# A copy moved from ScalarE to GpSimd, and four groups of column pieces divided evenly between ScalarE and VectorE, in a spectral layer followed by two convolutions

## The chip, the cores and the metric

The kernel runs on all 8 cores of one Trainium2 chip. Each core makes 2 of the 16 images and nothing is exchanged between cores. The metric is device time in microseconds (us) of the slowest core. Engines: PE is TensorE (matmul), DVE is VectorE, ACT is ScalarE, POOL is GpSimd, SP is SyncE, which here only issues DMAs.

## The reference, cut to what matters

```python
# layer 0: x is 16 x 64 x 128 x 128, w1 is 64 x 64 x 20 x 20
x_ht = dht_2d(x)
out_ht = zeros; out_ht[:, :, :20, :20] = compl_mul2d(x_ht[:, :, :20, :20], w1)
y = dht_2d(out_ht) / (H * W)
y = gaussian_smoothing_4d(y)          # radius 4, over images, channels, rows, columns
mask = (abs(fftfreq(128)) <= 0.25)    # on the columns: 33 to 95 are zero
x = y * mask
# layer 1
out = bn0(x); out = conv3x3(out, w1); out = prelu1(bn1(out))
out = conv3x3(out, w2); out = bn2(out) + x
out = prelu2(out)
```

Columns 33 to 95 of the input of layer 1 are zero, so far enough inside them each output row holds one value repeated. Both convolutions are computed only for the columns outside, and the middle is filled by a copy.

## The kernel before, in words

**First half of the program (lines 466 to 810).** The images that a core needs, with the smoothing's neighbours, come in over DMA; TensorE turns them into 20 x 20 modes per channel, mixes the channels, and makes the smoothed rows of layer 0. The change does not touch it.

**The groups.** The two convolutions run over pairs of columns. The pairs that are computed for one image are cut into 9 groups (`G = 9`) of 4 pairs; group n = 9b + g is group g of image b, n = 0 to 17. Group 4 of each image (n = 4 and 13) holds the seam between right and left columns and writes 3 pairs. The 8 steps around a group, each on its own engine and each a function of the program:

- PE `lift_rows` (L1175) and `turn_z` (L1151): the first convolution's rows of group n + 4, and a transposition for group n + 5.
- ACT `neg_lift` (L589) and `zt_evac` (L580): read those two out of PSUM.
- DVE `prelu1` (L847) and `pair_sums` (L855), POOL `transform` (L386, L388): the activated rows of group n + 4 and, from them, the four transformed rows `v_f`. A ring of 3 groups.
- ACT `hi` (L618, L620): rounds `v_f` of group n + 3 to `v_hi`. DVE `lo` (L862): the remainder, `v_lo`, of group n + 2. Both are kept in a ring of 12 column pairs, with one place more, index `VS = 12`, that repeats the ring's column 0. PE reads 4 pairs at a time and the same one pair further on, so a group with n % 3 == 2 reads index 12. `hi` writes the high part's repetition itself (L620); the low part's is `repeat_lo` (L612), an ACT copy of 128x256 once in three groups: in group steps 1, 4, 7, 10 and 13, for the groups 3, 6, 9, 12 and 15.
- PE `conv2` (L1189, L1214): part 0, the products of `m12`, 6 matmuls and 6 more a pair further on; then, behind lift and transposition, part 1. The second six of part 0 wait for the next group's `v_lo`, and where g % 3 == 2 for `v_lo_repeated`.
- ACT `step` (L629): reads part 0 out of PSUM into `m12`. POOL `sums_and_differences` (L396, L397): `pq`.
- DVE `sum2` (L880) and `final_sum` (L890): `y3`, the finished columns.
- `columns`: writes `y3` to the output buffer `obuf` in pieces. There are four pieces to a group (half of the rows, column parity), and eight short ones where g is 4. `SCATTERED_BY_ACT` gives 3 of the 4 to ACT (L595) and `SCATTERED_BY_DVE` 1 to DVE (L916); from `EVEN_FROM` on it is two and two.

**Order.** Every engine's order is written out by hand: its `step` for group n runs the parts named above in a fixed order, and semaphores hold it back. In ACT's step: `m12` of n, `neg` of n + 4, `zt` of n + 5, the `fill`s of the table `FILL_AT` (L605, copies of 128x928 into the middle columns, steps 10 to 16), `columns` of n - 1, `repeat_lo` of n + 2, `hi` of n + 3. In DVE's: `lo` of n + 2, `prelu1` of n + 4, `columns` of n - 1, `sum2` of n, `pair_sums` of n + 4, `final_sum` of n. In POOL's: `pq` of n, `transform` of n + 4, and behind it, at n = 9 and 12, a subtraction of 126x512 (L308).

**The second image.** While the groups of image 0 run, PE also makes the inverse transform and the first convolution of image 1 (L1105, L1139). In the groups of image 1 it has none of that, and ACT has the fills. Image 0 is stored by SP as its fills end; image 1 is stored at the very end, by SP and ACT, when both engines' `columns` of n = 17 are done.

Of the kernel before, what the change touches and what calls it, by code (L numbers as in the profile page):

```python
# [5 lines left out]
ACT = mybir.ActivationFunctionType  # L6
ALU = mybir.AluOpType
F32 = mybir.dt.float32
# [5 lines left out]
B = IMAGES // CORES  # L14
# [61 lines left out]
G = 9  # L76
# [6 lines left out]
LA = 4  # L83
# [11 lines left out]
VS = 12  # L95
# [11 lines left out]

SCATTERED_BY_ACT, SCATTERED_BY_DVE = ((0, 0), (0, 1), (1, 0)), ((1, 1),)
SCATTERED_LAST_BY_ACT, SCATTERED_LAST_BY_DVE = ((0, 0), (0, 1)), ((1, 0), (1, 1))
EVEN_FROM = B * G - 4  # L110


FILL_AT = {10: ((0, 0),), 11: ((0, 1),), 12: ((0, 2),), 13: ((0, 3),), 14: ((1, 0), (1, 1)), 15: ((1, 2),), 16: ((1, 3),)}
# [13 lines left out]
def conv_seq_kernel(nc, x, wmix, wconv, pcol, prow, fwd, f2tab, cblur, ytab, lift, rowfun, ident, out):  # L127
    with ExitStack() as ctx:
        def sem(name):
            return ctx.enter_context(nc.semaphore(name))  # L130

        def sb(name, shape, dt=F32, stack=ctx):
            return stack.enter_context(nc.sbuf_tensor(name, shape, dt))
# [55 lines left out]
        v_lo = sb("v_lo", [128, VS + 2, 4, N // 2], F32R)  # L189
# [68 lines left out]
        v_lo_ready = sem("v_lo_ready")  # L258
# [11 lines left out]
        v_lo_repeated = sem("v_lo_repeated")  # L270
# [39 lines left out]
        def column_pieces(n, pieces):  # L310

            b, g = n // G, n % G
            e = 4 * g + 1
            for e0, ne in [(e, 4)] if g != 4 else [(e, 1), (e + 2, 2)]:
                w0 = 2 * e0 + 92 if e0 < EPAD else 2 * (e0 - EPAD - 1)
                q = (e0 - e) * N
                for half, par in pieces:
                    src = y3[par * C:(par + 1) * C, n % 2, q:q + ne * N].rearrange(
                        "p (e h) -> p e h", e=ne)[:, :, half * 64:half * 64 + 64]
                    dst = obuf[half * C:(half + 1) * C, b, :, w0 + par:w0 + par + 2 * ne - 1:2]  # L320
                    yield dst.rearrange("p h e -> p e h"), src, SIGN2[par * C:(par + 1) * C]
# [49 lines left out]
        def _(pool):  # L371
# [7 lines left out]
            def transform(j):  # L379


                pool.wait_ge(act_ready, j + 1)
                if j >= AR:
                    pool.wait_ge(v_lo_ready, j - AR + 1)
                a, v = act_f[:, j % AR], v_f[:, j % AR]
                pool.tensor_tensor(v[:, :, 0:4:3, :], a[:, :, 0:N].rearrange("p e (h s) -> p e s h", s=2),  # L386
                                   a[:, :, 2:2 + N].rearrange("p e (h s) -> p e s h", s=2), ALU.subtract)
                pool.tensor_tensor(v[:, :, 2, :], a[:, :, 2:2 + N:2], a[:, :, 1:1 + N:2],  # L388
                                   ALU.subtract).then_inc(v_ready, 1)

            def sums_and_differences(g):

                pool.wait_ge(m12_out, g + 1)
                if g > 0:
                    pool.wait_ge(y2_ready, g)
                pool.tensor_tensor(pq[:, :, 0], m12[:, :, 0], m12[:, :, 1], ALU.add)  # L396
                pool.tensor_tensor(pq[:, :, 1], m12[:, :, 0], m12[:, :, 1], ALU.subtract).then_inc(pq_ready, 1)  # L397
# [53 lines left out]
            def yt_rest(t):  # L451

                pool.wait_ge(yt_hi_ready, 3 * (B - 1) + t + 1)
                pool.wait_ge(v_ready, done)
                yt_second_part(pool, t).then_inc(yt_lo_by_pool, 1)
                pool.wait_ge(yt_lo_by_pool, t)

            for j in range(LA, B * G + LA):
                sums_and_differences(j - LA)
                if j < B * G:  # L460
                    transform(j)
                done = min(j + 1, B * G)
                if j in POOL_YT_AT:
                    yt_rest(POOL_YT_AT[j])

        @block.scalar
        def _(act):
# [10 lines left out]
            for n in range(NX):  # L478
                if n >= 2:

                    act.wait_ge(x_used, n - 1)
                for part, _, landed in x_pieces(n):
                    act.wait_ge(*landed)
                    act.activation(x_hi[:, n % 2, part], ring[:, n % XR, part], ACT.Copy).then_inc(x_hi_ready, 1)  # L484
                if n > 0:
                    take_rows(n - 1)
# [85 lines left out]
            def zt_evac(b, j):  # L572
                act.wait_ge(zt_full, G * b + j + 1)
                if j % G == 4:

                    act.activation(zt[:, 0:192], bank[0:3 * NP, TURN_BANK, 0:192], ACT.Copy)
                    act.activation(zt[:, 192:320], bank[0:3 * NP, TURN_BANK, 192:320], ACT.Copy, scale=0.0)
                    last = act.activation(zt[:, 320:512], bank[0:3 * NP, TURN_BANK, 320:512], ACT.Copy)
                else:
                    last = act.activation(zt[:, :], bank[0:3 * NP, TURN_BANK, :], ACT.Copy)  # L580
                last.then_inc(zt_out, 1)

            def yt_split(b, t):
                act.wait_ge(yt_out, 3 * b + t + 1)
                act.activation(yt_hi[:, 4 * t:4 * t + 4, :], yt[:, 4 * t:4 * t + 4, :], ACT.Copy).then_inc(yt_hi_ready, 1)

            def neg_lift(b, j):
                act.wait_ge(z1_full, G * b + j + 1)
                act.activation(neg1[:, :], bank[:, Z1_BANK, :], ACT.Relu, scale=-1.0).then_inc(neg1_ready, 1)  # L589

            def columns(n):

                act.wait_ge(y3_ready, n + 1)
                for dst, src, sign in column_pieces(n, SCATTERED_LAST_BY_ACT if n >= EVEN_FROM else SCATTERED_BY_ACT):
                    last = act.activation(dst, src, ACT.Copy, scale=sign)  # L595
                last.then_inc(cols_out[0], 1)

            def fill(b, part):


                if (b, part) == (0, 0):
                    for written in cols_out:
                        act.wait_ge(written, G)
                rows = slice(part * C // FILL, (part + 1) * C // FILL)
                act.activation(obuf[:, b, rows, MID0:MID1], obuf[:, 0, rows, MID0 - 1:MID0].to_broadcast(  # L605
                    [128, C // FILL, MID1 - MID0]), ACT.Copy).then_inc(last_mid_ready if b else mid_ready, 1)

            def repeat_lo(n):


                act.wait_ge(v_lo_ready, n + 1)
                act.activation(v_lo[:, VS], v_lo[:, 0].bitcast(F32), ACT.Copy).then_inc(v_lo_repeated, 1)  # L612

            def hi(b, j):
                act.wait_ge(v_ready, G * b + j + 1)
                act.wait_ge(v1_ready, G * b + j + 1)
                at = 4 * (j % 3)
                last = act.activation(v_hi[:, at:at + 4], v_f[:, (G * b + j) % AR], ACT.Copy)  # L618
                if j % 3 == 0:
                    last = act.activation(v_hi[:, VS], v_f[:, (G * b + j) % AR, 0], ACT.Copy)  # L620
                last.then_inc(v_hi_ready, 1)

            def step(b, g, more):
                if g >= 0:
                    act.wait_ge(m12_full, G * b + g + 1)
                    if G * b + g > 0:

                        act.wait_ge(pq_ready, G * b + g)
                    act.activation(m12[:, :, :, :], bank[:, B_BANK, :].rearrange("p (e s h) -> p e s h", e=4, s=2),  # L629
                                   ACT.Copy).then_inc(m12_out, 1)  # L630
                if g + LA < more:
                    neg_lift(b, g + LA)
                if g + LA + 1 < more:
                    zt_evac(b, g + LA + 1)
                for image, part in FILL_AT.get(G * b + g, ()):
                    fill(image, part)
                if G * b + g > 0 and g >= 0:
                    columns(G * b + g - 1)
                if g > 0 and (g + 2) % 3 == 0 and g + 2 < more:
                    repeat_lo(G * b + g + 2)  # L640
                if 0 <= g + HI < more:
                    if g >= 0:

                        act.wait_ge(conv_full, G * b + g + 1)
                        if G * b + g == 0:
                            act.wait_ge(kept, 1)
                    hi(b, g + HI)
                if g == 0:
                    yt_split(b, TURN_Y_AT[0])
                elif g in TURN_Y_AT and more > G:  # L650
                    yt_split(b + 1, TURN_Y_AT[g])
# [35 lines left out]
        def _(dve):  # L687
# [223 lines left out]
            def columns(b, g):  # L911

                n = G * b + g
                dve.wait_ge(y3_ready, n + 1 + (n == B * G - 1))
                for dst, src, sign in column_pieces(n, SCATTERED_LAST_BY_DVE if n >= EVEN_FROM else SCATTERED_BY_DVE):
                    last = dve.tensor_scalar(dst, src, sign, None, ALU.mult)  # L916
# [473 lines left out]
```

## Time and profile before

| | |
|---|---|
| median of 3 runs (lowest to highest) | 338.52 us (338.19 to 340.49) |
| profiled execution: its own time | 338.85 us |
| span of its slowest core, which is profiled (all cores: 334.4 to 337.1) | 337.1 us |
| PE busy | 292.8 us, 87% |
| DVE busy | 236.5 us, 70% |
| ACT busy | 218.1 us, 65% |
| POOL busy | 99.0 us, 29% |
| HBM read and written | 50.87 MB and 8.39 MB |

The span is the time from the first to the last instruction of one core; the execution's own time is 1.75 us more. In a view by time, a row gives the start in us from the span's start, the busy time in us, engine, line, operation, the tensors written and read with their sizes, how many instructions the row joins, and in brackets how long the engine sat idle before it and which instruction released it. The busy shares are means over stages of different kinds: input and modes up to some 150 us, the mixing and the first convolution's start up to some 205 us, the groups of image 0 up to 276 us, those of image 1 up to 320 us, and the last stores.

### The profile page before, as it was taken

To read this page: it belongs to the slowest core of one execution; us is meant where nothing else is said; L and a number is where in the kernel's file an instruction comes from. 1 tells how busy PE (TensorE), PEld (TensorE's weight loads), DVE (VectorE), ACT (ScalarE), POOL (GpSimd) and SP (SyncE) were. 2 spreads that over 40 slices of the span, in tenths; PEclk is the share of its full clock that TensorE was granted. 3 is DMA by queue.
4 is the path that set the end of the run, shared out by engine and by line. 5 is a ranking of instruction groups with operands and counts; after the bars stand their busy time and mean duration, and the time that the engine had idled before them with its cause. 6 is when DMAs were issued, how large, how long until landed. Compare 5 with 4: busy or idle time off the path is not lost.

```text
span 337.1 us, 6931 instructions; the slowest of 8 cores (334.4 to 337.1 us)
## 1 busy us (share of the span) xinstructions
PE 292.8 (87%) x2328; PEld 280.7 (83%) x2328; DVE 236.5 (70%) x355; ACT 218.1 (65%) x324; POOL 99.0 (29%) x116
## 2 busy tenths in 40 slices
PE   0799999999999898999999999999999998969400
PEld 0799998888999898899998798999999997969400
DVE  0578887788988787656565348998787886776800
ACT  2667765767877667210025568899998999989500
POOL 8000000000000000022685048466564465663300
PEclk9999999999999999999999999999999999968955
DMA  6999999999999999997000000000000005870087
GB/s 148 329 332 337 332 342 339 318 318 336 339 340 336 334 320 323 337 336 259 8 2 2 1 0 2 2 0 4 2 0 0 3 1 126 196 180 0 3 243 255
DMA packets 13546, 59.70 MB, mean 177 GB/s; under 512 B 1740, under 2 KB 2504, under 8 KB 12488
## 3 DMA queue, kind: packets, MB, share of 16 engines
q1 hardware_dynamic: 13192, 57.16, 52.6%
q10 hardware_dynamic: 320, 2.10, 1.9%
q8 instruction: 20, 0.33, 0.4%
q14 instruction: 14, 0.11, 0.1%
HBM read 50.87 MB, written 8.39 MB: 176 GB/s over the span
## 4 chain that ended last, share of the span: by engine, by line
PE 41%; DMA 30%; ACT 10%; DVE 6%; issue 4%; SPq 2%; POOL 1%; ACTq 0%; DVEq 0%; POOLq 0%
DMA ring<-in_x_dram 30%; PE bank L1189 9%; PE bank L1057 7%; PE bank L1139 7%; PE bank L1175 4%; ACT obuf L595 3%; PE bank L1105 3%; PE bank L1040 3%; DVE x_lo L750 3%; ACT x_hi L484 2%; PE bank L1020 2%; PE bank L1214 2%; PE bank L1151 2%; SPq L340 2%; ACT obuf L605 1%
## 5 line engine op out<-in xcount | busy, mean ns | idle before, releaser
L750 DVE TENSOR_TENSOR x_lo<-ring,x_hi 128x1280 fp32r<-128x1280 f32 (+1 forms) x65 | 95.0, 1467 | 18.6 <-ACT x_hi L484 17.8
L484 ACT ACTIVATE x_hi<-ring 128x1280 fp32r<-128x1280 f32 (+1 forms) x65 | 81.6, 1259 | 40.3 <-DMA ring<-in_x_dram 39.9
L1020 PE MATMUL bank<-x_hi,fwd_split 128*80 128x256 f32 x640 | 86.1, 285 | 16.4 <-ACT x_hi L484 16.0
L1020 PEld LDWEIGHTS bank<-x_hi,fwd_split 128*80 128x80 f32 x640 | 77.5, 151 | 20.8 <-issue 20.6
L1189 PE MATMUL bank<-v_hi,w_hi 128*128 128x256 f32 x144 | 43.1, 299 | 5.3 <-ACT v_lo L612 4.5
L302 POOL TENSOR_TENSOR xx<-hbuf 64x40 f32<-64x40 f32 (+1 forms) x8 | 2.7, 337 | 141.6 <-ACT hbuf L495 138.7
L1026 PE MATMUL bank<-x_lo,fwd_split 128*80 128x256 f32 x320 | 44.2, 284 | 0.0
L595 ACT ACTIVATE obuf<-y,coef 64x256 f32<-64x256 f32 (+2 forms) x56 | 38.9, 695 | 3.3 <-DVE y L890 1.6
L1189 PE MATMUL bank<-v_hi,w_lo 128*128 128x256 f32 x144 | 41.1, 285 | 0.0
L1189 PE MATMUL bank<-v_lo,w_hi 128*128 128x256 f32 x144 | 41.0, 285 | 0.0
L1026 PEld LDWEIGHTS bank<-x_lo,fwd_split 128*80 128x80 f32 x320 | 37.3, 148 | 0.0
L1189 PEld LDWEIGHTS bank<-v_hi,w_hi 128*128 128x128 f32 x144 | 28.1, 195 | 6.5 <-issue 6.2
L396 POOL TENSOR_TENSOR pq<-m 128x256 f32<-128x256 f32 x18 | 17.1, 951 | 40.5 <-ACT m L629 39.4
L386 POOL TENSOR_TENSOR v_f<-act_f 128x512 f32<-128x512 f32 x18 | 21.3, 1182 | 24.5 <-DVE act_f L847 24.3
L1189 PEld LDWEIGHTS bank<-v_lo,w_hi 128*128 128x128 f32 x144 | 28.1, 195 | 0.3
L1189 PEld LDWEIGHTS bank<-v_hi,w_lo 128*128 128x128 f32 x144 | 28.0, 194 | 0.0
L862 DVE TENSOR_TENSOR v_lo<-v_f,v_hi 128x1024 fp32r<-128x1024 f32 x18 | 23.5, 1307 | 5.5 <-ACT v_hi L618 4.1
L847 DVE SCALAR_TENSOR_TENSOR act_f<-neg,coef,bank 128x512 f32<-128x512 f32 x18 | 13.4, 743 | 15.0 <-ACT neg L589 15.0
L1057 PE MATMUL bank<-xx,ring 128*128 128x112 f32 x200 | 22.5, 275 | 0.0
L1057 PEld LDWEIGHTS bank<-xx,ring 128*128 128x128 f32 x200 | 22.4, 192 | 0.0
L740 DVE COPY tbuf<-bank 128x160 f32<-128x160 f32 x32 | 14.4, 449 | 10.0 <-PE bank L1000 10.0
L618 ACT ACTIVATE v_hi<-v_f 128x1024 fp32r<-128x1024 f32 x18 | 19.0, 1056 | 2.2 <-PE bank L1214 1.6
(133 smaller groups left out, 500.1 us busy)
## 6 DMA issues: line engine op xcount, KB each, us to landing
ring<-in_x_dram SPq DMA_DIRECT2D x63, 640.0 KB, 16.7
ring<-in_wmix_dram SPq DMA_DIRECT2D x10, 640.0 KB, 19.2
out_dram<-obuf SPq DMA_DIRECT2D x12, 512.0 KB, 5.7
out_dram<-obuf ACTq DMA_DIRECT2D x4, 512.0 KB, 10.9
w_f<-in_wconv_dram SPq DMA_DIRECT2D x1, 768.0 KB
f_sb<-in_f2tab_dram SPq DMA_DIRECT2D x1, 487.0 KB, 18.6
ring<-in_x_dram SPq DMA_DIRECT2D x1, 384.0 KB, 15.7
prow_sb<-in_prow_dram SPq DMA_DIRECT2D x1, 320.0 KB, 17.3
```

Of the source, the lines that this page charges most:

```text
L386: pool.tensor_tensor(v[:, :, 0:4:3, :], a[:, :, 0:N].rearrange("p e (h s) -> p e s h", s=2), a[:, :, 2:2 + N].rearrange("p e (h s) -> p e ...
L396: pool.tensor_tensor(pq[:, :, 0], m12[:, :, 0], m12[:, :, 1], ALU.add)
L484: act.activation(x_hi[:, n % 2, part], ring[:, n % XR, part], ACT.Copy).then_inc(x_hi_ready, 1)
L595: last = act.activation(dst, src, ACT.Copy, scale=sign)
L618: last = act.activation(v_hi[:, at:at + 4], v_f[:, (G * b + j) % AR], ACT.Copy)
L750: dve.tensor_tensor(x_lo[:, n % 2, part], ring[:, n % XR, part], x_hi[:, n % 2, part].bitcast(F32), ALU.subtract).then_inc(x_lo_ready, 1)
L862: last = dve.tensor_tensor(v_lo[:, at:at + 4], v_f[:, n % AR], v_hi[:, at:at + 4].bitcast(F32), ALU.subtract)
L1020: pe.matmul(full, fwd_split[:, t, i * NF:i * NF + BF], x_hi[:, n % 2, i * XW:(i + 1) * XW], start=i + t == 0, stop=False)
L1026: last = pe.matmul(full, fwd_split[:, 0, i * NF:i * NF + BF], x_lo[:, n % 2, i * XW:(i + 1) * XW], start=False, stop=i == BI - 1)
L1057: last = pe.matmul(flat[:, at:at + MIX_WIDE], ring[:, n % XR, m * 128:(m + 1) * 128], xx[cut][:, x_at:x_at + MIX_WIDE], start=True, stop=True)
L1139: last = pe.matmul(bank[:, z_bank(b, n), 0:12 * NP], w[:, 2 * kh + t, :], v[:, 12 * k + t:12 * k + t + 12, :], start=m == 0, stop=m == len ...
L1189: last = pe.matmul(halves[m], w[:, 2 * m + t, :], v[:, at:at + 4, m, :], start=t == 0 and k == 0 and m == ms[0], stop=t == 1 and k == 2 an ...
```

## The change

The copy of the low part of the repeated column is issued by POOL instead of ACT, in the same five steps, between POOL's `pq` of that step and its `transform`. And `EVEN_FROM` goes from 14 to 10, so that the pieces of the groups 10, 11, 12 and 13 are divided two and two; each group's pieces are written one step later, so these are steps 11 to 14.

```diff
-EVEN_FROM = B * G - 4
+EVEN_FROM = G + 1
...
+            def repeat_lo(n):
+                pool.wait_ge(v_lo_ready, n + 1)
+                pool.tensor_copy(v_lo[:, VS], v_lo[:, 0].bitcast(F32)).then_inc(v_lo_repeated, 1)
+
             for j in range(LA, B * G + LA):
                 sums_and_differences(j - LA)
+                if (j - LA) % 3 == 1 and j - LA + 2 < B * G:
+                    repeat_lo(j - LA + 2)
                 if j < B * G:
                     transform(j)
...
-            def repeat_lo(n):
-                act.wait_ge(v_lo_ready, n + 1)
-                act.activation(v_lo[:, VS], v_lo[:, 0].bitcast(F32), ACT.Copy).then_inc(v_lo_repeated, 1)
-
...
                 if G * b + g > 0:
                     columns(G * b + g - 1)
-                if g > 0 and (g + 2) % 3 == 0 and g + 2 < more:
-                    repeat_lo(G * b + g + 2)
```

ACT, steps 13 and 14 of the groups (image 1), before:

```order
L629 ACTIVATE m<-bank 128x512
L589 ACTIVATE neg<-bank 128x512
L605 ACTIVATE obuf<-obuf 128x16x58
L595 ACTIVATE obuf<-y,coef 64x4x64 x3
L612 ACTIVATE v_lo<-v_lo 128x256
L618 ACTIVATE v_hi<-v_f 128x1024
L629 ACTIVATE m<-bank 128x512
L605 ACTIVATE obuf<-obuf 128x16x58 x2
L595 ACTIVATE obuf<-y,coef 64x64 x3
L595 ACTIVATE obuf<-y,coef 64x2x64 x3
L618 ACTIVATE v_hi<-v_f 128x1024
```

and the same two steps now (lines of the changed file):

```order
L631 ACTIVATE m<-bank 128x512
L597 ACTIVATE neg<-bank 128x512
L613 ACTIVATE obuf<-obuf 128x16x58
L603 ACTIVATE obuf<-y,coef 64x4x64 x2
L620 ACTIVATE v_hi<-v_f 128x1024
L631 ACTIVATE m<-bank 128x512
L613 ACTIVATE obuf<-obuf 128x16x58 x2
L603 ACTIVATE obuf<-y,coef 64x64 x2
L603 ACTIVATE obuf<-y,coef 64x2x64 x2
L620 ACTIVATE v_hi<-v_f 128x1024
```

One piece and the copy are gone from step 13, one piece of each size from step 14. Steps 11 and 12 lose one piece each, step 10 the copy.

DVE, one of the steps 11 to 13, before (`obuf` is the column pieces, `y<-pq` is `sum2`, `y<-y` is `final_sum`):

```order
L862 TENSOR_TENSOR v_lo<-v_f,v_hi 128x1024
L847 SCALAR_TENSOR_TENSOR act_f<-neg,coef,bank 128x4x128
L916 TENSOR_SCALAR obuf<-y,coef 64x4x64
L880 TENSOR_TENSOR y<-pq,bank 128x4x2x64
L855 TENSOR_TENSOR v_f<-act_f 128x4x64
L890 SCALAR_TENSOR_TENSOR y<-y,pcol_sb 128x512
```

and now:

```order
L862 TENSOR_TENSOR v_lo<-v_f,v_hi 128x1024
L847 SCALAR_TENSOR_TENSOR act_f<-neg,coef,bank 128x4x128
L916 TENSOR_SCALAR obuf<-y,coef 64x4x64 x2
L880 TENSOR_TENSOR y<-pq,bank 128x4x2x64
L855 TENSOR_TENSOR v_f<-act_f 128x4x64
L890 SCALAR_TENSOR_TENSOR y<-y,pcol_sb 128x512
```

The second piece stands ahead of `sum2`.

POOL, step 13 (and the same in steps 1, 4, 7 and 10):

```order
 L396 TENSOR_TENSOR pq<-m 128x4x64
 L397 TENSOR_TENSOR pq<-m 128x4x64
+L462 CAST v_lo<-v_lo 128x256
 L386 TENSOR_TENSOR v_f<-act_f 128x4x2x64
 L388 TENSOR_TENSOR v_f<-act_f 128x4x64
```

The copy goes behind `pq` and ahead of the transform. The orders of PE and SP are the same in both kernels.

## Rows read from the trace of the kernel before

**Rows 1.** Windows: busy us of each engine, granted PE clock, DMA share, GB/s.

```profile
216.00:276.00 60.00, 59.99 (x458) 57.48 (x457) 50.64 (x70) 55.31 (x95) 34.33 (x37) 1.00 0.01 2
276.00:306.00 30.00, 25.50 (x189) 24.99 (x188) 20.66 (x30) 28.11 (x44) 16.96 (x19) 0.89 0.59 141
306.00:320.00 14.00, 9.79 (x80) 9.29 (x78) 12.48 (x20) 10.29 (x15) 5.85 (x6) 0.96 0.01 2
320.00:337.00 17.00, 0.00 (x0) 0.00 (x0) 0.00 (x0) 0.15 (x1) 0.00 (x0) 0.50 0.79 247
...
299.20:305.20 6.00, 5.96 (x27) 5.99 (x28) 2.49 (x5) 4.98 (x9) 1.42 (x2) 0.51 0.42 109
```

**Rows 2.** Waits, groups stage: engine, line waited for, us, times, longest.

```profile
PE bank L1189 <- ACT v_lo L612: 4.5, 2, 3.0
```

**Rows 3.** Timeline of ACT, steps 10 to 15.

```profile
281.06 0.42 ACT L612 ACTIVATE v_lo<-v_lo 128x256 fp32r<-128x256 f32 x1
281.39 1.04 ACT L618 ACTIVATE v_hi<-v_f 128x1024 fp32r<-128x1024 f32 x1
282.72 0.60 ACT L629 ACTIVATE m<-bank 128x512 f32<-128x512 f32 x1 [0.29 <-PE bank L1189]
283.56 0.60 ACT L589 ACTIVATE neg<-bank 128x512 f32<-128x512 f32 x1 [0.24 <-PE bank L1175]
...
285.40 2.32 ACT L595 ACTIVATE obuf<-y,coef 64x256 f32<-64x256 f32 x3
287.75 1.06 ACT L618 ACTIVATE v_hi<-v_f 128x1024 fp32r<-128x1024 f32 x1
288.71 0.58 ACT L629 ACTIVATE m<-bank 128x512 f32<-128x512 f32 x1
289.19 0.59 ACT L589 ACTIVATE neg<-bank 128x512 f32<-128x512 f32 x1
...
299.00 1.04 ACT L618 ACTIVATE v_hi<-v_f 128x1024 fp32r<-128x1024 f32 x1
301.01 0.60 ACT L629 ACTIVATE m<-bank 128x512 f32<-128x512 f32 x1 [0.97 <-PE bank L1189]
...
303.24 2.82 ACT L595 ACTIVATE obuf<-y,coef 64x64 f32<-64x64 f32 x6
306.09 1.06 ACT L618 ACTIVATE v_hi<-v_f 128x1024 fp32r<-128x1024 f32 x1
```

**Rows 4.** Timeline of PE: the two waits for the copy.

```profile
281.62 0.36 PE L1189 MATMUL bank<-v_hi,w_hi 128*128 128x256 f32 x1 [1.54 <-ACT v_lo L612]
...
299.24 0.55 PE L1189 MATMUL bank<-v_hi,w_hi 128*128 128x256 f32 x1 [2.96 <-ACT v_lo L612]
```

**Rows 5.** Timeline of POOL: `pq` of 10 and its follower, step 12's end, `pq` of 13.

```profile
277.81 0.75 POOL L397 TENSOR_TENSOR pq<-m 128x256 f32<-128x256 f32 x1
...
293.41 1.56 POOL L308 TENSOR_TENSOR yt_lo<-yt,yt_hi 126x512 fp32r<-126x512 f32 x1
...
296.61 0.72 POOL L397 TENSOR_TENSOR pq<-m 128x256 f32<-128x256 f32 x1
```

**Rows 6.** Groups by shape, POOL: mean ns of one.

```profile
L436 POOL COPY w_g<-w_f 128x256 f32<-128x256 f32 x1 | 0.4, 396 | 0.5 <-POOL w_g L435 0.5
```

**Rows 7.** Timeline of DVE: column pieces beside an idle and a busy POOL, the last `lo`.

```profile
278.56 0.46 DVE L916 TENSOR_SCALAR obuf<-y,coef 64x256 f32<-64x256 f32 x1
...
290.82 0.87 DVE L916 TENSOR_SCALAR obuf<-y,coef 64x256 f32<-64x256 f32 x1
...
307.26 1.23 DVE L862 TENSOR_TENSOR v_lo<-v_f,v_hi 128x1024 fp32r<-128x1024 f32 x1 [0.59 <-ACT v_hi L618]
308.51 1.57 DVE L916 TENSOR_SCALAR obuf<-y,coef 64x256 f32<-64x256 f32 x2
```

**Rows 8.** The instructions of line 916: ns min/median/max.

```profile
L916 DVE TENSOR_SCALAR obuf<-y,coef x24: 298/469/1211, 220.5 to 319.5; 64x256 f32<-64x256 f32 x20, 64x64 f32<-64x64 f32 x2, 64x128 f32<-64x128 f32 x2
```

## The prediction, made before the changed kernel was run

> **What bounds the kernel now.** I read the busy time by windows first. From 216 to 276 us, the groups of image 0, PE is busy 59.99 of 60.00 us at full granted clock; from 276 to 306, groups 10 to 14 of image 1, PE falls to 25.50 of 30 and ACT is the fullest with 28.11; from 306 to 320 the fullest is DVE with 12.48 of 14; the last 17 us have no compute and move 247 GB/s [rows 1]. So the stage that the change touches is 30 us of ACT, and around it lie stages that it can't shorten: what ACT gives to others in image 0 is off the path, and the last stores start later or earlier as a whole, but last as long. Then the waits: in the whole groups stage PE waits for the copy of the repeated column twice, 4.5 us in all [rows 2], and both times lie in image 1, 1.54 us before the second half of group 11's part 0 and 2.96 us before that of group 14 [rows 4]. Last the timelines of ACT, POOL and DVE in that stage, which show what PE's lateness costs ACT in turn [rows 3], when POOL is free [rows 5], and what a column piece costs DVE [rows 7, 8].
>
> The end of the chain that the change can move is group 17's `hi`, which starts at 306.09 [rows 3]. It releases DVE's last `lo`, for which DVE had sat idle 0.59 us [rows 7]; what follows has the same instructions in both kernels. So I work out how much earlier this `hi` starts, and take the same off the span.
>
> **The change, part by part.** Durations of ACT are from start to start, since its instructions overlap a little.
>
> (a) Copy off ACT, image 1. It costs 281.39 - 281.06 = 0.33 us [rows 3], in steps 10 and 13: 0.66 us. In image 0 the three copies lie beside a PE that is never idle, and count nothing; if PE's cover were gone they would be worth 1.0 us more.
>
> (b) A piece less in steps 11, 12 and 13. Three take 287.75 - 285.40 = 2.35 us up to the next instruction [rows 3], one 0.78: 2.35 us for the three steps.
>
> (c) Step 14 has six short pieces in 306.09 - 303.24 = 2.85 us [rows 3]; two less are 0.95 us.
>
> (d) Step 11's waits. ACT's `m12` came 282.72 - 281.39 = 1.33 us behind `hi`, where an unhindered one comes 288.71 - 287.75 = 0.96 behind; `neg` 0.84 behind `m12` instead of 0.48 [rows 3]. Both waited on PE, which had waited for the copy. Now the copy comes from POOL, whose `pq` of group 10 ends at 277.81 + 0.75 = 278.56 [rows 5]. The trace has no such POOL copy within the groups; the nearest row is a copy of the same size, 0.40 us [rows 6], the bounds are that and, were it stretched beside DVE as column pieces are, 1.2 us [rows 8]. Ready between 279.0 and 279.8, it is there before PE's first idle, which began at 281.62 - 1.54 = 280.08 [rows 4]. PE runs 1.5 us ahead, ACT's two waits are gone: 0.37 + 0.36 = 0.73 us.
>
> (e) Step 14's wait. `m12` came 301.01 - 299.00 = 2.01 us behind `hi` instead of 0.96: 1.05 us, of which part is that PE ran at 0.51 of its clock after its long idle [rows 1, 3]. Not all goes. POOL's order there is `pq` 12, transform, the 1.56 us subtraction, `pq` 13, copy. The subtraction ended at 294.97 [rows 5]; step 12 starts 0.33 + 0.73 + 0.78 = 1.84 us earlier, so now it ends near 293.1. `pq` 13 takes 297.33 - 295.39 = 1.94 us with DVE beside it (its second half is the row at 296.61 [rows 5]), and the copy 0.4: ready at 295.5. PE's six matmuls then need 0.95 us at full clock, so ACT could read at 296.6. ACT itself would be there at 299.00 - 3.74 + 0.96 = 296.2, with 3.74 = 0.66 + 0.73 + 2.35. So 0.4 us of wait stays, and 0.65 us is won.
>
> Sum on ACT: 0.66 + 2.35 + 0.95 + 0.73 + 0.65 = 5.34 us.
>
> (f) What DVE takes back. It gets one full piece more in steps 11 to 13 and two short ones more in step 14: 5 instructions. A piece costs 0.46 us beside an idle POOL and 0.87 beside a busy one, two in a row 1.57 [rows 7]; the extremes are 0.30 and 1.21 [rows 8]. DVE's room: 30 - 20.66 = 9.34 us idle from 276 to 306 [rows 1]; the stage gets 5.34 us shorter, so 4.0 us of room are left. Cheapest, 3 x 0.46 + 2 x 0.30 = 2.0 us fit in and cost nothing. Dearest, 3 x 1.21 + 2 x 0.87 = 5.4 us are 1.4 more than the room, and 0.3 more for the copy beside them: 1.7 us late. At 0.87 each they are 4.35, 0.35 over, and not all room can be used, as part of it is waits for PE's sums. POOL is busy in over half of that stage (16.96 of 30 [rows 1]), more densely once it is compressed, so I take a little under the middle of 0 and 1.7: 0.8 us. A gain from DVE is excluded: nothing is taken off it.
>
> The trace shows a piece going from 0.46 to 0.87 and at worst 1.21 us when POOL is busy. The Trainium skill ("SBUF — State Buffer", section on SBUF's two separate sides) has the shared port pair as "an exclusive lock, not a bandwidth split", held for the whole instruction, by whichever of the two engines starts first. This is the page's case against the change: by it, each added piece can wait for one whole POOL instruction, and (f) would be nearer its dear end; the sum would then be 3.6 us instead of 4.5.
>
> (g) POOL's copies in image 0, three of 0.4 us: POOL has 34.33 of 60 us busy there [rows 1] and waits for `m12` in each step, so they go into idle time. PE's cover is the risk: each copy must be there before the second half of part 0 one step later, but behind `pq` it comes before ACT's copy did (in step 10 from 278.56 against 281.06 [rows 3, 5]), and PE did not wait for that one. Cost nothing, at the dear end 0.5 us.
>
> Net 5.34 - 0.8 = 4.5 us. The profiled execution took 338.85 us, so 334.3; against the median of 338.52 shown, which lies 0.3 below that execution, it is 4.2 less, and I keep 334.3.
>
> **Rivals.** One per cent of 338.5 is 3.4 us, about what a measurement of this kernel can tell from no change; so the line for faster is 335.1.
>
> Rival 1, DVE becomes the bound. For it: by (f) it has little room left, and 306 to 320 is DVE's stage already. Against: it idles 0.59 us before the last `lo` [rows 7], and a third of its time before that [rows 1]. Price: 1.7 us of slip and 0.5 more from (g) instead of 0.8, so 5.34 - 2.2 = 3.1 us: 335.7; with (f)'s instructions all at 1.21, another 0.7: 336.4.
>
> Rival 2, the copy comes late in step 14. POOL has three long operations ahead of it; if each is stretched as its `pq` were (1.94 against 1.46 unhindered), the copy comes 1.0 us later, PE idles over 2 us more than now forecast and falls to the lower clock (1.2 instead of 2.4 GHz, as between 299.2 and 305.2 [rows 1]). Then its six matmuls take 0.7 us more. ACT loses 1.7, and DVE's slip, 0.8, is hidden within it: 5.34 - 1.7 = 3.6 us: 335.2.
>
> Rival 3, slower. The place is DVE in steps 11 to 14, between `prelu1` and `final_sum`. It decides from the point where DVE's added work is the 4.0 us of room and the 5.34 gained together, 9.3 us, or 2.3 us in each of four steps. If both pieces wait for a POOL operation each, 2 x 1.21 - 0.46 = 1.96 us more per step; if the operations with two inputs in SBUF around them are stretched by the denser POOL as a piece is (0.4 each, two of them), 2.8 us. Four steps are 11.0 us, 1.7 over: 340.5. Against it: two pieces in a row took 1.57 us, not 2.4, with POOL at work [rows 7], and POOL's total work grows by only 0.8 us in image 1.
>
> Rival 4, the change doesn't do what it says: the profile's core is the slowest of 8 but another binds, or the time that ACT wins is waited out on PE. PE's 25.50 us in that stage hold some 3 that it lost at half clock (5.96 busy at 0.51 [rows 1]), so 22.6 are to fit in 24.7: close enough that a part of ACT's gain, 0.5 to 2 us, may be waited out on PE, 334.9 to 336. As no gain at all (338) I hold it for unlikely, since PE and ACT both lose a wait.
>
> **How the numbers follow.** Forecast, 333.2 to 335.1: 0.60. Rival 1, 335 to 336.7: 0.18. Rival 2, 334.8 to 336: 0.08. Rival 4: 0.10. Rival 3, 339 to 341: 0.04. Predicted time 334.3, the likeliest case. The low end is everything at its cheap bound, 5.34 + 0.4 (no wait in step 14) = 5.7 under the median, 332.8; the high end takes in rival 1 with its outer price and most of rival 4, 337.0. Faster by over 1%: 0.58 of the forecast, and 0.12 of rivals 1, 2 and 4, together 0.70. Slower by over 1%: only rival 3, and not all of it, 0.03. Within 1%: 0.27.
>
> **What would show each step.** (a) to (c): ACT's `hi` of groups 13 to 17 start 0.3, 1.9, 2.6, 3.7 and about 5 us earlier, with image 0 unmoved. (d): no wait of PE before group 11's second half. (e): that wait stays at group 14, at 1 to 1.7 us instead of 2.96, and the granted clock near 300 us stays at 1.0 instead of 0.51. (f): DVE's idle before `lo` of 14 to 16 is gone, and `lo` 17 either still waits for `hi` (no slip) or follows its own engine without a wait (rival 1). (g): PE between 216 and 276 stays without idle. Wrong would be the prediction if the last `hi` comes early but the stores don't, or if DVE's column pieces take over 0.9 us each on average in steps 11 to 14.

## The result, and the profile after

The changed kernel takes 337.11 us, the median of 16 runs (336.04 to 339.49), against 338.55 for 16 runs of the kernel before. The ratio is 0.9956, with a 95% interval of 0.9939 to 0.9972: 1.5 us, or 0.44%, faster, where 4.2 were forecast. The time lies above the stated range, by 0.1 us. One of the 16 runs before (360.16 us) was in a second, slower state of the chip, and the ratios here leave such runs out.

The profiled execution took 336.84 us. Its slowest core is core 4 with a span of 335.2 us; the rows below are of that core unless a sentence says otherwise. The two profiles differ by a us and more ahead of the changed stage, so times are compared from an anchor in it: ScalarE's `m12` of group 10, at 276.23 us before and at 275.74 after. From there to the issue of the last stores by ScalarE the kernel before took 320.28 - 276.23 = 44.05 us. I call this the stage's length.

ScalarE's timeline after (start, busy us, engine, line, operation; lines of the changed file, where `hi` is L620, `m12` L631, the pieces L603):

```profile
280.61 1.06 ACT L620 ACTIVATE v_hi<-v_f 128x1024 fp32r<-128x1024 f32 x1
...
285.41 1.06 ACT L620 ACTIVATE v_hi<-v_f 128x1024 fp32r<-128x1024 f32 x1
...
294.13 1.49 ACT L603 ACTIVATE obuf<-y,coef 64x256 f32<-64x256 f32 x2 [0.69 <-DVE y L890]
295.64 1.06 ACT L620 ACTIVATE v_hi<-v_f 128x1024 fp32r<-128x1024 f32 x1
297.87 0.60 ACT L631 ACTIVATE m<-bank 128x512 f32<-128x512 f32 x1 [1.17 <-PE bank L1189]
...
302.19 1.06 ACT L620 ACTIVATE v_hi<-v_f 128x1024 fp32r<-128x1024 f32 x1
...
318.35 6.41 ACTq L326 DMA_DIRECT2D out_dram<-obuf  x4
```

The stage is 318.35 - 275.74 = 42.61 us long, 1.44 less than before, which agrees with the measured 1.5. The last `hi`, which the forecast used as its mark, starts 302.19 - 275.74 = 26.45 us after the anchor, against 29.86 before [rows 3]: 3.41 us won so far. From it to the stores it takes 16.16 us instead of 14.19 (320.28 - 306.09): 1.97 us are given back behind the mark, in a stretch with the same instructions. One wait is new to ScalarE, 0.69 us in step 13 for VectorE's `y3`; the one for TensorE in step 14 did not shrink (1.17 us, 0.97 before [rows 3]).

The waits of the stage (engine, line, waited for: us in total, times, longest):

```profile
POOL pq L396 <- ACT m L631: 10.2, 5, 3.1
...
POOL pq L396 <- DVE y L880: 3.9, 2, 3.4
ACT m L631 <- PE bank L1189: 3.6, 3, 1.3
PE bank L1189 <- POOL v_lo L462: 3.0, 1, 3.0
ACT obuf L603 <- DVE y L890: 2.5, 3, 0.9
PE bank L1189 <- DVE v_lo L862: 1.5, 1, 1.5
```

TensorE waits for the copy once, not twice [rows 2], but for 3.0 us, and then 1.5 us for VectorE's `lo`, for which it did not wait before. The busy time by windows, the first and second as in [rows 1]:

```profile
276.00:306.00 30.00, 26.81 (x210) 26.41 (x208) 27.70 (x35) 26.84 (x40) 21.48 (x23) 0.94 0.59 141
306.00:318.00 12.00, 6.83 (x53) 6.37 (x53) 11.09 (x19) 7.29 (x11) 3.94 (x5) 1.00 0.01 2
```

VectorE goes from 20.66 to 27.70 us of 30 with 5 instructions more, GpSimd from 16.96 to 21.48. VectorE is now the fullest engine. VectorE's and GpSimd's timelines show how it gets there. VectorE, `lo` (L862) of groups 13 to 17, and what lies between two of them:

```profile
281.77 1.23 DVE L862 TENSOR_TENSOR v_lo<-v_f,v_hi 128x1024 fp32r<-128x1024 f32 x1 [0.77 <-ACT v_hi L620]
282.91 0.74 DVE L847 SCALAR_TENSOR_TENSOR act_f<-neg,coef,bank 128x512 f32<-128x512 f32 x1
283.68 1.94 DVE L916 TENSOR_SCALAR obuf<-y,coef 64x256 f32<-64x256 f32 x2
285.65 0.69 DVE L880 TENSOR_TENSOR y<-pq,bank 128x512 f32<-128x512 f32 x1
...
287.26 1.77 DVE L862 TENSOR_TENSOR v_lo<-v_f,v_hi 128x1024 fp32r<-128x1024 f32 x1
...
293.95 1.74 DVE L862 TENSOR_TENSOR v_lo<-v_f,v_hi 128x1024 fp32r<-128x1024 f32 x1
...
300.09 1.75 DVE L862 TENSOR_TENSOR v_lo<-v_f,v_hi 128x1024 fp32r<-128x1024 f32 x1
...
305.35 1.75 DVE L862 TENSOR_TENSOR v_lo<-v_f,v_hi 128x1024 fp32r<-128x1024 f32 x1
```

GpSimd, `pq` of groups 11, 12 and 13 (L396, L397), and the copy:

```profile
282.35 1.24 POOL L396 TENSOR_TENSOR pq<-m 128x256 f32<-128x256 f32 x1 [2.30 <-ACT m L631]
283.55 0.73 POOL L397 TENSOR_TENSOR pq<-m 128x256 f32<-128x256 f32 x1
...
287.16 0.78 POOL L396 TENSOR_TENSOR pq<-m 128x256 f32<-128x256 f32 x1 [1.15 <-ACT m L631]
287.90 1.73 POOL L397 TENSOR_TENSOR pq<-m 128x256 f32<-128x256 f32 x1
...
293.35 1.26 POOL L396 TENSOR_TENSOR pq<-m 128x256 f32<-128x256 f32 x1 [0.26 <-POOL yt_lo L308]
294.58 1.71 POOL L397 TENSOR_TENSOR pq<-m 128x256 f32<-128x256 f32 x1
296.24 0.39 POOL L462 CAST v_lo<-v_lo 128x256 fp32r<-128x256 f32 x1
```

In step 11 `lo` starts at 281.77, ahead of `pq` at 282.35: `lo` takes 1.23 us, `pq` is held and takes 1.24 + 0.73. In step 12 VectorE is late, because its two pieces of step 11 took 1.94 us beside the transform. `pq` starts first, at 287.16; `lo`, at 287.26, takes 1.77, and the second half of `pq`, behind it, 1.73. The same pair of operations costs VectorE 0.5 us more and GpSimd another 0.5 (2.47 against 1.93 from the first half's start to the second's end) once `pq` comes first. From there every `lo` takes 1.74 us or more, up to the last. (On core 3 the last is 1.22 us; the other six cores are as this one.) The copy takes 0.39 us, as in [rows 6]; it is late, not long.

### The profile page after: what moved, and what is told of

It is laid out like the page before. It is cut to its first block, busy times and chain, and to the rows that moved or that the text cites. A ratio compares the mean times of both kernels' runs of the same rounds, so it can differ in the third digit from the quotient of the medians.

```text
span 334.2 us, 6931 instructions; the slowest of 8 cores (332.7 to 335.2 us)
## 1 busy us (share of the span) xinstructions
PE 290.9 (87%) x2328; PEld 279.5 (84%) x2328; DVE 242.3 (72%) x360; ACT 213.6 (64%) x314; POOL 102.8 (31%) x121
## 4 chain that ended last, share of the span: by engine, by line
PE 43%; DMA 30%; DVE 8%; ACT 5%; issue 5%; POOL 3%; SPq 1%; DVEq 0%; ACTq 0%; POOLq 0%
DMA ring<-in_x_dram 30%; PE bank L1189 10%; PE bank L1057 7%; PE bank L1139 7%; PE bank L1175 3%; PE bank L1105 3%; PE bank L1020 3%; PE bank L1040 3%; DVE x_lo L750 3%; PE bank L1214 3%; ACT x_hi L492 2%; PE bank L1151 2%; DVE obuf L916 2%; PE bank L1026 1%; DVE mixed L787 1%
## 5 line engine op out<-in xcount | busy, mean ns | idle before, releaser
L603 ACT ACTIVATE obuf<-y,coef 64x256 f32<-64x256 f32 (+2 forms) x51 | 35.7, 701 | 4.2 <-DVE y L890 2.5
L396 POOL TENSOR_TENSOR pq<-m 128x256 f32<-128x256 f32 x18 | 16.9, 936 | 35.6 <-ACT m L631 31.4
L862 DVE TENSOR_TENSOR v_lo<-v_f,v_hi 128x1024 fp32r<-128x1024 f32 x18 | 25.6, 1421 | 1.8 <-ACT v_hi L620 1.4
L620 ACT ACTIVATE v_hi<-v_f 128x1024 fp32r<-128x1024 f32 x18 | 19.1, 1061 | 2.3 <-PE bank L1214 1.6
```

The source lines that it names most:

```text
L862: last = dve.tensor_tensor(v_lo[:, at:at + 4], v_f[:, n % AR], v_hi[:, at:at + 4].bitcast(F32), ALU.subtract)
```

## The experiments

All ratios are against the kernel before, run on the same chip beside them; the stage's length is from each one's profile, on its slowest core, from the same anchor; the last column has the shortest and the longest stage of its eight cores. What a kernel gains by its ratio and by its stage agrees to within a us. The stage is one execution's, but its eight cores run the same program, so a difference between two kernels is taken as real here where their ranges do not overlap.

| kernel | median us | ratio (95% interval) | last `hi` | last `lo` | stage | all cores |
|---|---|---|---|---|---|---|
| before (core 0) | 338.5 | 1 | 29.86 | 31.03 | 44.05 | 43.37 to 44.05 |
| the whole change | 337.11 | 0.9956 (0.9939 to 0.9972) | 26.45 | 29.61 | 42.61 | 42.06 to 42.64 |
| e1 copy alone | 336.18 | 0.9936 (0.9914 to 0.9957) | 27.49 | 28.64 | 41.75 | 41.63 to 41.79 |
| e2 pieces alone | 338.29 | 0.9993 (0.9975 to 1.0011) | 26.88 | 29.61 | 43.02 | 43.02 to 43.09 |
| e3 copy ahead of `pq` | 337.23 | 0.9955 (0.9937 to 0.9973) | 25.77 | 29.31 | 42.75 | 42.26 to 42.75 |
| e4 subtraction a step later | 337.65 | 0.9975 (0.9956 to 0.9993) | 25.96 | 29.50 | 42.91 | 42.45 to 43.04 |
| e5 GpSimd's work cut | 333.93 | 0.9851 (0.9827 to 0.9876) | 24.22 | 25.39 | 38.40 | 38.38 to 38.43 |
| e6 ScalarE's copy first | 337.38 | 0.9962 (0.9948 to 0.9976) | 28.19 | 29.35 | 42.37 | 42.28 to 42.44 |
| e7 split from group 13 | 335.34 | 0.9893 (0.9871 to 0.9915) | 26.59 | 27.80 | 40.82 | 40.78 to 41.17 |
| e8 split from group 12 | 335.68 | 0.9917 (0.9898 to 0.9936) | 26.61 | 27.84 | 40.86 | 40.86 to 41.29 |
| e9 from 12, copy ahead | 336.39 | 0.9937 (0.9918 to 0.9955) | 25.78 | 28.73 | 41.73 | 41.70 to 42.17 |
| e10 split of 10 and 13 | 336.09 | 0.9926 (0.9909 to 0.9944) | 25.95 | 28.00 | 41.28 | 40.83 to 41.28 |
| e11 `pq` behind `lo` | 336.13 | 0.9928 (0.9912 to 0.9944) | 26.61 | 28.27 | 41.30 | 41.24 to 41.54 |
| e12 e11 and e4 | 337.12 | 0.9949 (0.9934 to 0.9963) | 25.91 | 28.24 | 41.52 | 41.52 to 41.73 |

**Either half alone.** e1 is the changed kernel with `EVEN_FROM = B * G - 4`; e2 is the kernel before with `EVEN_FROM = G + 1`.

> Only the copy moves to GpSimd; the pieces of groups 10 to 13 stay three and one. All times here are counted from ScalarE's m12 of group 10 (276.23 before, 275.74 with the whole change). Theory D (VectorE's added pieces, and what GpSimd's denser work does to all of its instructions, take the gain back): VectorE keeps its idle before the lo of groups 14 to 17, the last lo still waits for hi, and the step from hi 17 to the stores' issue stays at 14.2 us as before, not 16.2; ScalarE wins its 0.66 us of copies and 1 to 1.7 us of waits, so 336.2 to 337.0 against 338.5, as fast as the whole change or faster. Theory P (the copy's place behind GpSimd's long chain in step 13 is the loss): the wait of TensorE at group 14 stays near 3 us, and the gain is under 1 us, 337.6 to 338.4.

> Only the pieces are divided two and two from group 10 on; the copy stays on ScalarE, behind its pieces. Theory D: VectorE's steps 11 to 14 get about 1 us longer each, the last lo starts without waiting for hi; ScalarE wins 3.3 us, of which 1.5 to 2 us are lost again between hi 17 and the stores, so 336.5 to 337.5. Theory P: without GpSimd's late copy the split is worth nearly all of ScalarE's 3.3 us, 335.0 to 335.8.

The copy alone shortens the stage by 2.3 us, more than the whole change (1.44): putting the pieces on top costs 0.86 us of the stage (0.3 to 1.0 over the cores), while the two ratios are not told apart. The pieces alone are not told from no change by their time, and shorten the stage by 1.0: of 3.0 us won at the last `hi`, 2.0 are lost behind it. Their 338.29 us lie above both ranges of the expectation (336.5 to 337.5, and 335.0 to 335.8), so theory D's figure missed here too. In e1 the last `lo` waits for `hi` and runs unheld:

```profile
304.59 1.23 DVE L862 TENSOR_TENSOR v_lo<-v_f,v_hi 128x1024 fp32r<-128x1024 f32 x1 [1.44 <-ACT v_hi L620]
```

and from `hi` to the stores it takes 41.75 - 27.49 = 14.26 us, as before. In e2, without any copy on GpSimd, `lo` is held from group 15 on (in the whole change from 14 on); the rows are groups 14 to 17:

```profile
287.46 1.22 DVE L862 TENSOR_TENSOR v_lo<-v_f,v_hi 128x1024 fp32r<-128x1024 f32 x1
294.01 1.76 DVE L862 TENSOR_TENSOR v_lo<-v_f,v_hi 128x1024 fp32r<-128x1024 f32 x1
300.15 1.75 DVE L862 TENSOR_TENSOR v_lo<-v_f,v_hi 128x1024 fp32r<-128x1024 f32 x1
304.94 1.76 DVE L862 TENSOR_TENSOR v_lo<-v_f,v_hi 128x1024 fp32r<-128x1024 f32 x1
```

So the loss belongs to the pieces, not to the copy (theory D, and against theory P).

**Is the late copy the loss?** e3 has `repeat_lo` ahead of `sums_and_differences`; e4 has the subtraction one step later.

```diff
-POOL_YT_AT = {B * G - 5: 1, B * G - 2: 2}
+POOL_YT_AT = {B * G - 5: 1, B * G - 1: 2}
```

> The whole change, but GpSimd's copy stands ahead of pq in its step, not behind. In step 13 it then waits only for lo 15 and is ready about 2.9 us earlier. Theory P: the wait of TensorE at group 14 goes from 2.97 us to under 1, no low clock follows, and 1.5 us or more are won: 335.6 or less. Theory D: the wait goes, but the last lo is set by VectorE's own work and comes 0 to 0.7 us earlier: 336.4 to 337.1, hi 17 to the stores' issue grows above 16.2 us.

> The whole change, but GpSimd's subtraction of 126x512 that stood in step 12 is done in step 13, behind the copy and the transform. The copy of step 13 is then 1.3 to 1.6 us earlier. Theory P: at least 1 us won, 336.1 or less, TensorE waits about 1.5 us at group 14. Theory D: as in the kernel with the early copy, 0 to 0.7 us won, 336.4 to 337.1; VectorE's instructions of steps 12 and 13 are stretched no less, since GpSimd's total work is the same.

TensorE's wait at group 14 fell from 2.97 to 2.04 us in e3 and, on core 0, to 1.93 in e4; the last `hi` came 0.7 and 0.5 us earlier; and the last `lo` only 0.3 and 0.1. Neither kernel's slowest core has a shorter stage than the whole change's; on five cores of each it is 42.26 to 42.53 us, 0.1 to 0.4 shorter than 42.64. Ahead of the last `lo` it is VectorE that binds, as theory D had it. Both times lie above theory D's range of 336.4 to 337.1: e3 by 0.1 us, e4 by 0.6. Neither kernel brought TensorE's wait under 1 us, which was theory P's condition, so these two show how little the part that went is worth, not what a copy without any wait would be worth.

**Is it the pieces themselves, or being held by GpSimd?** e5 cuts three quarters of GpSimd's arithmetic in the stage.

```diff
+                few = slice(0, 1 if 11 <= g <= 14 else 4)
-                pool.tensor_tensor(pq[:, :, 0], m12[:, :, 0], m12[:, :, 1], ALU.add)
+                pool.tensor_tensor(pq[:, few, 0], m12[:, few, 0], m12[:, few, 1], ALU.add)
...
+                few = slice(0, 1 if 15 <= j <= 17 else 4)
-                a, v = act_f[:, j % AR], v_f[:, j % AR]
+                a, v = act_f[:, j % AR, few], v_f[:, j % AR, few]
```

> The whole change, but GpSimd's pq of groups 11 to 14 and its transform of groups 15 to 17 work on one of the four column pairs only (three quarters of that arithmetic is left out); VectorE's instructions are all there. Theory D1 (the loss is VectorE's instructions being held up by GpSimd's): lo falls back from 1.75 to 1.23 us, two pieces from 1.5 to 1.9 to about 0.95, VectorE's steps 11 to 14 from 6.0 to about 5.0 us, and the stores are issued 39.5 to 40.5 us after the anchor instead of 42.6: about 334.5. Theory D2 (the added pieces' own time is the loss, whatever GpSimd does): VectorE's steps stay above 5.5 us, stores at 41.5 or later, 336 or more.

VectorE's step from `lo` 14 on, with all its instructions (the pieces are L918 here):

```profile
288.00 1.23 DVE L864 TENSOR_TENSOR v_lo<-v_f,v_hi 128x1024 fp32r<-128x1024 f32 x1
289.14 0.74 DVE L849 SCALAR_TENSOR_TENSOR act_f<-neg,coef,bank 128x512 f32<-128x512 f32 x1
289.91 0.92 DVE L918 TENSOR_SCALAR obuf<-y,coef 64x256 f32<-64x256 f32 x2
290.87 0.69 DVE L882 TENSOR_TENSOR y<-pq,bank 128x512 f32<-128x512 f32 x1
...
302.54 1.23 DVE L864 TENSOR_TENSOR v_lo<-v_f,v_hi 128x1024 fp32r<-128x1024 f32 x1 [0.50 <-ACT v_hi L622]
```

`lo` is back at 1.23 us, two pieces are 0.92, and the last `lo` waits for `hi` again. The stage is 38.40 us, shorter than either theory said, and 5.65 less than before, more than the 5.34 that I had summed for ScalarE. This kernel also shortens GpSimd's own chain, so its 4.2 us over the whole change bound both together; but it shows that the added pieces as such fit.

**Where the copy's gain comes from.** e6 is the kernel before with `repeat_lo` ahead of `columns` in ScalarE's step.

> The kernel before, with ScalarE's copy put ahead of its column pieces instead of behind them; nothing is moved to GpSimd, pieces stay three and one. If what the copy's move brings is TensorE's wait (1.54 and 2.96 us), and with it ScalarE's 0.73 and 1.05, it is nearly all here: stores 1.5 to 1.9 us earlier than before (42.2 to 42.6 after the anchor), 336.8 to 337.2. If it is ScalarE's time, 0.66 us, that counts, or GpSimd's place, at most 0.5 us is won: 338.2.

The stage is 1.68 us shorter, without anything moved to another engine; the time, 337.38 us, is 0.2 above the range that I gave. TensorE's wait before group 11's second half is gone, and at group 14 0.74 us are left of 2.96:

```profile
295.83 0.36 PE L1189 MATMUL bank<-v_hi,w_hi 128*128 128x256 f32 x1 [0.74 <-ACT v_lo L612]
```

So of e1's 2.3 us, 1.7 come from the copy being early. The other 0.6 fit what ScalarE is relieved of (0.66 by the prediction's (a)); no run separates that from the copy's new place. The 1.7 are the slowest core's, where TensorE ran at 0.51 of its clock behind the 2.96 us wait [rows 1]; on cores 1, 5 and 7, whose stage was 43.4 us before, e6 gains 1.0 to 1.1.

**How many pieces VectorE can take.** e7 is the whole change with `EVEN_FROM = B * G - 5`, e8 with `B * G - 6`, e10 with the set (10, 13, 14, 15, 16, 17) in its place; e9 is e8 with e3's order.

> The copy on GpSimd, and only the short pieces of group 13 divided two and two beside groups 14 to 17. Theory D1: one step's pieces fit into VectorE's idle; ScalarE's step 14 is 0.95 us shorter and the last lo still waits for hi or just not: stores at 41.0 to 41.6, against 41.7 with the copy alone; 335.5 to 336.1. If any piece on VectorE costs what it gives: 41.7 or later.

> As before it, with group 12's pieces divided as well. Theory D1: VectorE is at its limit from step 13 on; between the split from 13 and the whole change, stores at 41.2 to 42.2, 335.6 to 336.6, and the last lo follows VectorE's own work without a wait.

> Copy on GpSimd; two and two only for the groups 10 and 13 (and 14 to 17), so one step with an added full piece, two without, then the short ones. If VectorE's being late feeds itself, its steps 12 and 13 stay stretched after the one piece: lo at 1.75 us in them, stores at 41.3 or later. If each added piece costs only itself, VectorE is back in its rhythm by step 13 and the stores come at 40.8, as with the split from 13.

> Split from group 12 on, and GpSimd's copy ahead of pq in its steps. With the split from 12 alone ScalarE's m12 of group 14 waits 0.86 us for TensorE, which waits 1.71 us for the copy. The early copy is there 1.9 us sooner: m12 14 comes 0.8 us earlier. If VectorE keeps up, the stores come at 40.0 to 40.3, 334.7; if VectorE binds from there on, at 40.8 as without it, 335.4, and GpSimd's later pq could make it 41.2.

With group 13's short pieces alone the stage is 3.2 us shorter than before, and 335.34 us is the lowest median of the full versions here (e8's ratio overlaps with it). Group 12's pieces on top change nothing on the slowest core (40.86): ScalarE is 0.8 us earlier at `hi` 16 and waits that for TensorE, which waits 1.71 us for the copy. There `lo` stays near 1.23 us. But on four of e8's cores the last two `lo` are held and the stage is 41.27 to 41.29 us, within what I had expected. Here are `pq` of group 14 and `lo` of group 16, first on core 0 and then on core 1:

```profile
298.99 1.21 DVE L862 TENSOR_TENSOR v_lo<-v_f,v_hi 128x1024 fp32r<-128x1024 f32 x1
299.42 1.38 POOL L396 TENSOR_TENSOR pq<-m 128x256 f32<-128x256 f32 x1 [0.90 <-ACT m L631]
...
298.25 0.92 POOL L396 TENSOR_TENSOR pq<-m 128x256 f32<-128x256 f32 x1 [0.22 <-ACT m L631]
298.51 1.75 DVE L862 TENSOR_TENSOR v_lo<-v_f,v_hi 128x1024 fp32r<-128x1024 f32 x1
```

Both cores run the same program, and on both TensorE had waited 1.71 us for the copy. On core 0 its granted clock was then 0.51 (the 1.2 GHz level) from 296.60 to 300.10 us, ScalarE's `m12` waited 0.77 us for it, and `pq` came 0.43 us behind `lo`. On core 1 the clock was 1.00 in that stretch (296.10 to 299.60), `pq` came 0.26 us ahead of `lo`, and the stage is 0.41 us longer. So the core with the slower TensorE finished the stage first.

Now e10, which adds one piece in step 11 and none in 12 and 13; `lo` of groups 13 to 17 on core 0:

```profile
281.35 1.23 DVE L862 TENSOR_TENSOR v_lo<-v_f,v_hi 128x1024 fp32r<-128x1024 f32 x1 [0.75 <-ACT v_hi L620]
...
286.85 1.76 DVE L862 TENSOR_TENSOR v_lo<-v_f,v_hi 128x1024 fp32r<-128x1024 f32 x1
...
292.05 2.06 DVE L862 TENSOR_TENSOR v_lo<-v_f,v_hi 128x1024 fp32r<-128x1024 f32 x1 [0.17 <-ACT v_hi L622]
...
298.13 1.75 DVE L862 TENSOR_TENSOR v_lo<-v_f,v_hi 128x1024 fp32r<-128x1024 f32 x1
...
303.31 1.76 DVE L862 TENSOR_TENSOR v_lo<-v_f,v_hi 128x1024 fp32r<-128x1024 f32 x1
```

One piece more early in the stage, and `lo` of groups 14 and 15 is held on all eight cores, in steps that have no piece more than before. The first is held by `pq`. The second had waited 0.17 us for `hi`, so VectorE was not late there; it met GpSimd's subtraction, which had started at 291.48. The last two are held on cores 0, 2, 4 and 6 (stage 41.23 to 41.28 us) and not on 1, 3, 5 and 7 (40.83 to 40.87, as in e7): on core 1 `lo` of 16 starts at 298.50 and `pq` at 298.54. So a piece shifts every later meeting of the two engines, for better or worse, and that is what adding up the pieces cannot show; that a late VectorE stays late to the end, as the expectation has it, only half of the cores bear out. e9's early copy did what it was meant to (last `hi` 0.8 us earlier than in e8), but with TensorE's wait cut to 0.45 us `pq` of 14 started 22.55 us after the anchor, ahead of `lo` at 23.06, where on e8's core 0 it had started behind it (23.26 against 22.83). `lo` went to 1.75 us, and the stage is 0.9 us longer than on that core and 0.4 longer than on e8's core 1. I had given the outcome of a later `pq` 41.2 us; it was 41.73.

**Who comes first.** e11 makes `pq` wait for `lo` in steps 11 to 14; e12 has e4's table besides.

```diff
                 pool.wait_ge(m12_out, g + 1)
+                if 11 <= g <= 14:
+                    pool.wait_ge(v_lo_ready, g + 3)
```

> The whole change with one wait more: in steps 11 to 14 GpSimd's pq waits until VectorE's lo of that step is done. In the whole change pq starts first there, lo takes 1.75 us and the two pq together 2.5; where lo starts first (copy alone moved) it is 1.23 and 2.0. Theory O (who comes first is what costs): lo is 1.23 us in all steps, VectorE's steps 12 to 14 shorten by 0.5 us each, stores at 41.0 to 41.8 instead of 42.6, about 336. Theory S (the sum of work on two engines that exclude each other): the hold moves to other instructions (pieces, pair sums, final_sum), VectorE's steps stay near 6 us, stores at 42.2 or later, 337.

> The whole change with pq behind lo, and GpSimd's subtraction of 126x512 in step 13, behind the copy and the transform, instead of in step 12. With pq behind lo alone, lo 15 was still held (2.32 us) by that subtraction, the copy for group 14 came late (TensorE waits 3.08 us) and the stores were issued at 41.3. If these two holds are what is left, lo 15 is 1.23 us, TensorE waits under 2 us, and the stores come at 40.2 to 40.7: 335.1 to 335.6, the split from 13's 40.8 or a little better. If the subtraction only holds the next step's lo or final_sum instead, 41.2 or later, 336.1.

A wait that GpSimd did not need makes the stage 1.3 us shorter than the whole change's. On core 4, the slowest, `lo` is 1.21 to 1.23 us in all steps but one (on five other cores the last is 1.76 too, in step 15, which has no added wait), and in that one it met GpSimd's subtraction, which started first:

```profile
292.81 2.32 DVE L864 TENSOR_TENSOR v_lo<-v_f,v_hi 128x1024 fp32r<-128x1024 f32 x1
```

```profile
292.48 1.56 POOL L308 TENSOR_TENSOR yt_lo<-yt,yt_hi 126x512 fp32r<-126x512 f32 x1
```

e12 moved that subtraction away and missed: it then stood in front of the next `lo`,

```profile
297.65 2.30 DVE L864 TENSOR_TENSOR v_lo<-v_f,v_hi 128x1024 fp32r<-128x1024 f32 x1
```

and the stage was 41.52 us, no better than e11's 41.30. So both readings of e11's expectation have a part: the order is worth 1.3 us, and the long GpSimd instruction held a `lo` in both places where it was put.

## Why the prediction was wrong, by its own steps

- **The bound and the mark.** Right that ScalarE bound groups 10 to 14 and that image 0 and the stores don't move. Wrong in taking what follows the last `hi` as fixed: it was fixed only as long as `lo` waited for `hi`.
- **(a), (b), (d) held** as ScalarE's own time. `hi` of groups 13 and 14 start 4.87 and 9.67 us after the anchor, against 5.16 and 11.52 before: 0.29 and 1.85 us earlier, forecast 0.33 and 1.84. `hi` of group 15 is 2.6 us earlier, as forecast; that of 16 only 2.87 (19.90 against 22.77) of 3.7, for the reason under (e). There is no wait before group 11's second half. **(c)**, forecast at 0.95 us, is what e7 has over e1: 41.75 - 40.82 = 0.93 us.
- **(e) failed in size.** The wait in ScalarE's step 14 was to shrink by 0.65 us and stayed (1.17 us against 0.97 before), and step 13 got one of 0.69 us that was in no term. The copy was ready 1.6 us later than forecast (296.24 + 0.39 - 275.74 = 20.9 after the anchor, against 295.5 - 276.23 = 19.3); 1.0 of it is that `pq` of 13 took 2.94 us instead of 1.94. This is rival 2, held at 0.08. TensorE's low clock came with it (a mean of 0.89 of the granted clock between 293.0 and 299.2 us on this core, 0.79 on core 0), but it is not the loss: core 5 kept 1.00 through its whole stage, and that is 42.64 us long.
- **(f) failed, and is the step that decides.** I took 0.8 us of slip at the last `lo`; it was 1.97. I had priced the 5 added pieces, at up to 1.21 us, against 4.0 us of room. The pieces cost 7.07 us for 11 against 3.19 for 6 from anchor to last `lo`, 3.9 more, within my bounds. What I left out is that VectorE's other instructions are held too: its five `lo` went from 6.16 to 8.24 us, the pair sums from 1.94 to 2.99. They are 3.1 us that no piece explains. So the sign that I had named for it, pieces of over 0.9 us each, did not come: the six full ones of steps 11 to 13 took 0.84 us each. The other sign did, an early `hi` without early stores. Rival 1 had the place and the mechanism at 0.18, with 335.7 for its price, too little.
- **(g) held.** TensorE stayed busy from 216 to 276 us, as in [rows 1].

Rivals 1 and 2 came together, and I had priced them apart. The rows point to one cause: when ScalarE's steps shrink to 4.8 us, VectorE and GpSimd, which were kept out of step by ScalarE's `hi` and `m12`, run into each other. The sum that I needed was 5.34 less 1.9 for waits within ScalarE's chain and 1.97 behind it, which is 1.5.

The prediction set the Trainium skill's exclusive lock ("SBUF — State Buffer") beside the term (f), with a sum of 3.6 us by it, and kept to the rows' middle. The Trainium skill says on the same page, in its section "Who interferes with whom", that issue order decides which side waits, and that a VectorE instruction with two inputs in SBUF contends with a reading GpSimd instruction. The traces agree with both: `lo`, with two inputs in SBUF, takes 1.23 us first and 1.75 second, and L880, which has a PSUM operand, takes 674 to 692 ns in all 17 places of the changed kernel:

```profile
L880 DVE TENSOR_TENSOR y<-pq,bank x17: 674/690/692, 212.9 to 312.2; 128x512 f32<-128x512 f32 x17
```

```profile
L862 DVE TENSOR_TENSOR v_lo<-v_f,v_hi x18: 1211/1228/1771, 201.1 to 305.4; 128x1024 fp32r<-128x1024 f32 x18
```

## What to carry to other kernels

When work goes from a full engine to one with idle time, don't price the added instructions alone: if the receiver shares something with a third engine, look which of the two starts first in each step now, and whether that is kept by a wait that the change removes. Here VectorE's idle before `lo` kept `lo` ahead of `pq`; only a part of it was room to fill. Move half of what seems to fit and look whether the unmoved instructions got longer: one short step's pieces gave 3.2 us together with the copy, four steps' gave 1.4. And before moving an instruction to another engine because someone waits for it, put it earlier on its own: that was 1.7 of the copy's 2.3 us. When two engines can hold each other up, compare the cores of one execution: they run the same program with small shifts, and show what another order would cost.

## What I had not expected of the hardware

- Busy time holds waiting. VectorE's 27.70 us of 30 are in part time in which an instruction was held by GpSimd's; the same `lo` is 1.23, 1.75 or 2.3 us long by what it met.
- Where the two queues met with `pq` first, they alternated: `pq`'s first half, `lo`, `pq`'s second half, in 2.47 us of GpSimd and 1.77 of VectorE, against 1.93 and 1.23 when `lo` starts first.
- A slower TensorE can make the stage shorter: 40.86 us on e8's core 0, at 0.51 of the clock for 3.5 us, against 41.27 on core 1 at 1.00, because `pq` then came behind `lo`.
- A wait added on GpSimd (e11) makes the kernel faster than without it, 336.13 against 337.11 us (stages of 41.24 to 41.54 against 42.06 to 42.64 us over the cores).
